# A fused decoder layer on eight cores: biases as three bf16 rows in one matmul, the mixture accumulated beside the experts, and twelve weight slots

**Trace summary.** The page is one execution under the profiler, slowest core; times in us unless marked ns, Lnnn a source line. Parts: engine busy times, 40 slices in busy tenths (PEclk is TensorE's granted clock), DMA queues, the critical chain, the costliest instruction groups (busy, mean ns, idle before and its releaser), DMA issues.

```text
span 812.2 us, 12443 instructions; the slowest of 8 cores (791.8 to 812.2 us)
## 1 busy us (share of the span) xinstructions
PE 677.4 (83%) x3808; PEld 444.1 (55%) x3808; DVE 547.4 (67%) x1532; ACT 329.3 (41%) x863; POOL 361.7 (45%) x912
## 2 busy tenths in 40 slices
PE   3999768888888888888889867866769888999998
PEld 0333457677667677767668732634534456423337
DVE  5698388999999999899998975375951648100000
ACT  1667423445444454455344415354157435111110
POOL 6122297788888888789887730400400020000000
PEclk9999987999999999899998969996789998886665
DMA  3122000000000000000000005026000051207510
GB/s 81 48 63 59 1 0 1 2 1 2 1 1 2 1 2 1 1 2 2 1 1 2 1 27 155 0 60 181 1 1 1 2 175 32 87 1 231 170 67 6
DMA packets 12577, 29.91 MB, mean 37 GB/s; under 512 B 2512, under 2 KB 9296, under 8 KB 10208
## 3 DMA queue, kind: packets, MB, share of 16 engines
q1 hardware_dynamic: 12512, 29.12, 11.9%
HBM read 28.99 MB, written 0.13 MB: 36 GB/s over the span
## 4 chain that ended last, share of the span: by engine, by line
PE 38%; POOL 20%; DVE 18%; issue 6%; ACT 5%; DMA 2%; SPq 0%; POOLq 0%; DVEq 0%; ACTq 0%
POOL scratch L450 6%; PE PS L1511 4%; PE PS L1080 4%; DVE scratch L1636 4%; PE PS L1090 4%; PE PS L1498 2%; PE PS L1399 2%; DVE scratch L1876 2%; DMA scratch<-w_down 2%; PE PS L1490 2%; PE PS L1224 2%; PE PS L1101 2%; PE PS L1444 2%; PE PS L1548 2%; PE PS L1387 1%
## 5 line engine op out<-in xcount | busy, mean ns | idle before, releaser
L1636 DVE TENSOR_TENSOR scratch<-scratch 128x96 f32<-128x96 f32 (+2 forms) x320 | 132.6, 431 | 4.6 <-POOL scratch L599 0.6
L1080 PE MATMUL PS<-scratch 128*128 128x128 f32 x512 | 72.1, 294 | 3.1 <-DVE scratch L1630 2.3
L1080 PEld LDWEIGHTS PS<-scratch 128*128 128x128 f32 x512 | 69.8, 212 | 5.5 <-issue 2.5
L767 ACT ACTIVATE scratch<-PS 128x128 f32<-128x128 f32 x126 | 28.4, 276 | 96.7 <-PE PS L1114 96.7
L1029 PE MATMUL PS<-xT,scratch 128*128 128x512 f32 x128 | 60.2, 616 | 3.8 <-ACT betaT L711 2.1
L450 POOL TENSOR_TENSOR scratch<-scratch,A 128x192 f32<-128x192 f32 (+2 forms) x90 | 61.2, 680 | 4.7
L1101 PE MATMUL PS<-scratch 128*128 128x72 f32 x252 | 42.1, 291 | 21.5 <-ACT scratch L767 21.5
L1608 DVE SCALAR_TENSOR_TENSOR scratch<-PS,cw,scratch 128x511 f32<-128x511 f32 (+2 forms) x72 | 48.4, 740 | 13.6 <-ACT scratch L731 13.2
L1101 PEld LDWEIGHTS PS<-scratch 128*128 128x128 f32 x252 | 34.6, 199 | 35.5 <-issue 35.5
L1114 PE MATMUL PS<-ident,scratch 128*128 128x128 f32 x126 | 27.5, 302 | 30.3 <-DVE scratch L1694 30.3
L1090 PE MATMUL PS<-scratch 128*128 128x128 f32 x256 | 46.3, 337 | 6.2 <-POOL scratch L583 6.2
(11 more groups left out here) (272 smaller groups left out, 1647.9 us busy)
## 6 DMA issues: line engine op xcount, KB each, us to landing
scratch<-w_gate_up SPq DMA_DIRECT2D x12, 1024.0 KB, 8.1
scratch<-w_qkva SPq DMA_DIRECT2D x32, 128.0 KB, 2.1
KQ<-w_gate_up SPq DMA_DIRECT2D x2, 1024.0 KB, 5.6
VO<-w_gate_up SPq DMA_DIRECT2D x2, 1024.0 KB, 7.0
scratch<-w_down SPq DMA_DIRECT2D x12, 128.0 KB, 9.3
kept<-w_o SPq DMA_DIRECT2D x1, 1024.0 KB, 8.0
kept<-slots SPq DMA_DIRECT2D x1, 1024.0 KB, 5.9
scratch<-w_gate SPq DMA_DIRECT2D x1, 768.0 KB, 5.2
```

The lines of the kernel that those rows point to most:

```text
L1080: ins = nc.tensor.matmul(PS[:, DOT_FIRST[m % 2], s * 2 * NP * C:(s + 1) * 2 * NP * C].rearrange("p (a t) -> p a t", t=C), pick[:, s, :], o ...
L1636: return nc.vector.tensor_tensor(out=out, in0=N[m % 3][:, s0:s0 + HALF, y, :, t0:t1].rearrange("p s n t -> p n t s"), in1=err.unsqueeze(2) ...
```

**Old kernel.**

- time, median of 3: 805.29 us (800.28 to 807.93)
- span of the profiled execution: 812.2 us (cores 791.8 to 812.2)
- PE busy, whole span: 677.4 us, 83%
- DVE busy, whole span: 547.4 us, 67%
- POOL busy, whole span: 361.7 us, 45%
- mean granted clock, cores 0 to 3 / 4 to 7: 0.881 / 0.906
- granted clock of core 1, 720 to 740 / 740 to 760 us: 0.81 / 0.60
- first expert matmul to last transfer: 710 to 812 us

**Computes.**

```python
x  = _layernorm(x, norm_g, norm_b)                        # 512 x 256
se = _layernorm(slot_embeds, slot_g, slot_b) * scale      # 16 x 64 x 256
logits   = einsum('bnd,esd->bnes', x, se)
dispatch = softmax(logits, axis=1)
combine  = softmax(logits.reshape(B, N, -1), axis=-1)
slots = einsum('bnd,bnes->besd', x, dispatch)
gate  = gelu(einsum('besd,edf->besf', slots, Wg) + bg)
up    = einsum('besd,edf->besf', slots, Wu) + bu
eout  = einsum('besf,efo->beso', gate * up, Wd) + bd
return einsum('bns,bso->bno', combine, eout)
```

**Modification.**

1. The biases of all 16 experts are loaded three times into three groups of 16 partitions. GpSimd splits each f32 bias into three bf16 parts, whose sum is taken as the bias. One bf16 matmul of 96 contraction rows, with a left side that picks the rows of the pair, adds them.
2. The outputs of two pairs are multiplied with the combine weights as soon as both are kept: two matmuls with 64 and 64 output partitions and 512 token columns, f32, accumulated over the loop in one PSUM bank. At the end VectorE copies the bank, and 4 matmuls with a 128x64 fold matrix add both halves and turn them to token rows.
3. There are 12 weight slots. Two experts are loaded during the scan, three after the gate projection, three after the cross-attention and four in routing; four more are loaded into the first four slots, gate and up weights apart from the down weights.

```diff
-WS = 8
+WS = 12
...
+        spare_kept = keep(EW)
+        bias_stage = key_mem[:, 0:BIAS]
+        expert_rows = wg_early.rearrange("p h k c -> p (h k c)").bitcast(BF16)
...
-        pair_rows = sb("pair_rows", [2, P])
+        bias_parts = sb("bias_parts", [96, BIAS], BF16)
+        fold = sb("fold", [P, DO])
...
-        bias_rows = [key_mem[0:2, 0:BIAS], Kf[0:2, EW:EW + BIAS], Vf[0:2, EW:EW + BIAS], xw_mem[0:2, 0:BIAS]]
-        we += [cut(EW), Kf[:, 0:EW], Vf[:, 0:EW]]
+        low_slot = cut(EW)
         assert at[0] <= attention_end
+        assert late_end + EW <= SCR
+        spare_scratch = scratch[:, late_end:late_end + EW]
+        by_keys, by_slots = (kept[:, q:q + EW] for q in (key_at, wo_at))
+        we = [spare_kept, spare_scratch] + we + [low_slot, by_keys, by_slots, Kf[:, 0:EW], Vf[:, 0:EW]]
+        combined_T = gel[:, 0]
...
+            def gate_up_weights(e):
+                sp.dma_start(wgu[e % WS], w_gate_up[e]).then_inc(pair_loaded[e % WS // 2], 16)
+
+            def down_weights(e):
+                landed = pair_loaded[e // 2] if e < WS else down_reloaded[(e - WS) // 2]
+                sp.dma_start(wdn[e % WS], w_down[e]).then_inc(landed, 16)
+
+            def expert(e):
+                gate_up_weights(e)
+                down_weights(e)
+
+            expert(0)
+            sp.wait_ge(decay_ones_ready, 2 * C)
+            expert(1)
...
+            sp.wait_ge(gate_projected, H)
+            for e in range(2, 5):
+                expert(e)
             sp.wait_ge(parts_projected, NT)
             sp.dma_start(se, slots).then_inc(slots_loaded, 16)
             sp.dma_start(gb, norm_gb.partition_broadcast(P)).then_inc(slots_loaded, 16)
 
-            sp.wait_ge(gate_projected, H)
-            for e in range(3):
+            sp.wait_ge(slots_turned, ET // 2)
+            for j in range(3):
+                sp.dma_start(bias_stage[32 * j:32 * j + E], biases.rearrange("q j c -> (q j) c")).then_inc(biases_loaded, 16)
+            sp.wait_ge(cross_added, NT)
+            for e in range(5, 8):
                 expert(e)
-            sp.wait_ge(cross_added, NT)
-            for e in range(3, 6):
-                expert(e)
+            sp.wait_ge(mixture_constants_ready, 5)
+            expert(8)
+            sp.wait_ge(logits_ready, ET)
+            expert(9)
             sp.wait_ge(logits_turned_ready, NT)
-            pair_biases(0)
-            expert(6)
-            pair_biases(1)
-            pair_biases(3)
+            expert(10)
             sp.wait_ge(dispatch_turned, 2 * NT)
-            expert(7)
-            pair_biases(2)
-
-            for q in range(2, PAIRS):
-                sp.wait_ge(expert_out_ready, q - 1)
-                if q + 2 < PAIRS:
-                    pair_biases(q + 2)
-                if 2 * (q + 2) < E:
-                    expert(2 * (q + 2))
-                    expert(2 * (q + 2) + 1)
+            expert(11)
+            for q in range((E - WS) // 2):
+                sp.wait_ge(gate_up_ready, q + 1)
+                for e in (WS + 2 * q, WS + 2 * q + 1):
+                    gate_up_weights(e)
+            for q in range((E - WS) // 2):
+                sp.wait_ge(down_ready, q + 1)
+                for e in (WS + 2 * q, WS + 2 * q + 1):
+                    down_weights(e)
...
+            pool.wait_ge(gate_projected, H)
+            me.link(nc.gpsimd.memset(expert_rows[0:96, :], 0.0))
+            for j in range(3):
+                nc.gpsimd.tensor_copy(expert_rows[32 * j:32 * j + E, :].rearrange("p (e c) -> p e c", e=E),
+                                      ident[32 * j:32 * j + E, 32 * j:32 * j + E].unsqueeze(2).to_broadcast([E, E, SL])
+                                      ).then_inc(mixture_constants_ready, 1)
+            pool.wait_ge(mixture_constants_ready, 3)
+            nc.gpsimd.tensor_tensor(out=fold[:, :], in0=ident[:, 0:DO], in1=ident[:, DO:2 * DO], op=ALU.add).then_inc(mixture_constants_ready, 1)
+
+            pool.wait_ge(mixture_constants_ready, 4)
+            pool.wait_ge(biases_loaded, 48)
+            part = [(bias_stage[32 * j:32 * j + E], bias_parts[32 * j:32 * j + E, :]) for j in range(3)]
+            for left, kept_part in part:
+                me.did(nc.gpsimd.tensor_copy(kept_part, left))
+            for done in (1, 2):
+                me.settle()
+                for left, kept_part in part[done:]:
+                    me.did(nc.gpsimd.tensor_tensor(out=left, in0=left, in1=kept_part, op=ALU.subtract))
+                me.settle()
+                for left, kept_part in part[done:]:
+                    me.did(nc.gpsimd.tensor_copy(kept_part, left))
+            me.settle()
+            nc.gpsimd.tensor_copy(part[0][1][:, 0:1], part[0][1][:, 0:1]).then_inc(mixture_constants_ready, 1)
...
+            pe.wait_ge(mixture_constants_ready, 5)
+
             def pair_bias(q, out, columns):
 
-                return nc.tensor.matmul(out, pair_rows[:, :], bias_rows[q % 4][:, columns], start=False, stop=True,
+                return nc.tensor.matmul(out, expert_rows[0:96, q * P:(q + 1) * P], bias_parts[:, columns], start=False, stop=True,
                                         skip_group_check=True)
 
             def gate_up(q):
 
                 wait(pe, hidden_ready, q - 1)
-                wait(pe, biases_loaded[q % 4], 16 * (q // 4 + 1))
-                for j in range(2):
-                    wait(pe, expert_loaded[(2 * q + j) % WS], 32 * (2 * q // WS + 1))
+                wait(pe, pair_loaded[q % (WS // 2)], 64 if 2 * q < WS else 96)
                 for y in range(2):
                     bank = 2 * (q % 2) + y
                     for k in range(KT):
 
             def down(q):
                 wait(pe, hidden_kept, q + 1)
-                wait(pe, expert_out_ready, q - 1)
+                wait(pe, expert_out_ready, q)
+                if 2 * q >= WS:
+                    wait(pe, down_reloaded[q - WS // 2], 32)
                 for f in range(FT):
                     for j in range(2):
-                        nc.tensor.matmul(PS[SL * j:SL * (j + 1), 6 + q % 2, 0:DO], hT[:, q % 2, f, SL * j:SL * (j + 1)],
+                        nc.tensor.matmul(PS[SL * j:SL * (j + 1), 6, 0:DO], hT[:, q % 2, f, SL * j:SL * (j + 1)],
                                          wdn[(2 * q + j) % WS][:, f, :], start=(f == 0), stop=False,
                                          tile_position=(0, SL * j), skip_group_check=True)
-                pair_bias(q, PS[:, 6 + q % 2, 0:DO], slice(2 * F, BIAS)).then_inc(down_ready, 1)
+                pair_bias(q, PS[:, 6, 0:DO], slice(2 * F, BIAS)).then_inc(down_ready, 1)
+
+            def combine(q):
+
+                wait(pe, expert_out_ready, q + 2)
+                for j in range(2):
+                    ins = nc.tensor.matmul(PS[DO * j:DO * (j + 1), 7, :], eo[:, q + j, :], EC[:, q + j, :], start=(q == 0),
+                                           stop=(q == PAIRS - 2), tile_position=(0, DO * j), skip_group_check=True)
+                ins.then_inc(pairs_combined, 1)
 
 
             gate_up(0)
                 if q > 0:
                     down(q - 1)
                 turn(q)
+                if q % 2 == 1 and q > 1:
+                    combine(q - 3)
             down(PAIRS - 1)
-
-            pe.wait_ge(expert_out_ready, PAIRS)
+            combine(PAIRS - 2)
+
             for n in range(NT):
-                wait(pe, mixture_added, n - 1)
-                for e in range(ET):
-                    ins = nc.tensor.matmul(PS[:, 6 + n % 2, 0:DO], EC[:, e, n * P:(n + 1) * P], eo[:, e, :],
-                                           start=(e == 0), stop=(e == ET - 1))
-                ins.then_inc(combined, 1)
+                pe.wait_ge(combined_kept, n // 2 + 1)
+                nc.tensor.matmul(PS[:, n, 0:DO], combined_T[:, n * P:(n + 1) * P], fold[:, :], start=True,
+                                 stop=True).then_inc(combined, 1)
...
-                nc.vector.tensor_copy(eo[:, q], PS[:, 6 + q % 2, 0:DO]).then_inc(expert_out_ready, 1)
+                nc.vector.tensor_copy(eo[:, q], PS[:, 6, 0:DO]).then_inc(expert_out_ready, 1)
 
             gated(0)
             for q in range(PAIRS):
                 expert_outputs(q)
 
             dve.wait_ge(combine_sum_ready, 1)
+            dve.wait_ge(hidden_ready, PAIRS)
+            dve.wait_ge(pairs_combined, PAIRS // 2)
+            for half in range(2):
+                t = slice(half * L // 2, (half + 1) * L // 2)
+                nc.vector.tensor_copy(combined_T[:, t], PS[:, 7, t]).then_inc(combined_kept, 1)
             for n in range(NT):
                 dve.wait_ge(combined, n + 1)
-                nc.vector.scalar_tensor_tensor(out=xt[:, n, 0:DO], in0=PS[:, 6 + n % 2, 0:DO], scalar=dN[:, n:n + 1],
+                nc.vector.scalar_tensor_tensor(out=xt[:, n, 0:DO], in0=PS[:, n, 0:DO], scalar=dN[:, n:n + 1],
```

More of the change, by code:

```diff
@@ L125, in decoder_layer @@
         own_s = sb("own_s", [P, C])
-        SCR = 22900
+        SCR = 22976
         KEPT = 11024
```

(12 more changed lines are left out.)

**Estimate beforehand.** The prediction took TensorE to bound the kernel from 710 us on. Slots 2, gate and up biases 16, down biases 2.5 and mixture 3.5 made 24 us, less 2 for the clock: 783 us, range 774 to 793 us.

**Outcome.** New time over old: 0.9537, so faster.

| | before | after |
|---|---|---|
| time, median of 4 | 803.79 us | 767.11 us (765.53 to 783.89) |
| ratio, 95% interval | | 0.9537 (0.9489 to 0.9585) |
| span of the profiled execution | 812.2 us (core 1) | 764.0 us (core 4) |
| cores of that execution | 791.8 to 812.2 us | 758.3 to 764.0 us |
| mean granted clock, cores 0 to 3 / 4 to 7 | 0.881 / 0.906 | 0.915 / 0.924 |

The change is 36.7 us faster, 4.6%. The forecast was 783 us with a range of 774 to 793 us, so the direction was right and the gain was larger than any the range allowed. In some executions the cores of one die have a lower granted clock and the time is some per cent longer (783.89 us above was one); a ratio given with an interval leaves such executions out, so it can differ from the quotient of the medians.

What follows compares the result with a forecast made beforehand.

Steps and rivals of the forecast that it cites:

- TensorE sets the end of the expert stage: From 710 us on, the chain of waits is almost only TensorE, so TensorE time saved comes off the end.
- Biases, 16 + 2.5 = 18.5 us: Gate and up biases fall from 23.0 to at most 7.1 us, 16 less; down's small bias matmuls give 2 to 3.
- Twelve slots, 2 us, because TensorE waits little for weights: Weight loads of the experts: the twelve slots by themselves bring some 2 us.
- Mixture beside the experts, net 3 to 4 us: At the end 13.9 us go; 3.4 to 5.5 us enter the loop and about 6 us stay at the end.
- The clock may fall because denser matmuls follow each other, 2 us off: TensorE's granted clock may fall with denser matmuls, so 2 us were taken off the summed gain of 24 us.
- GpSimd splits the biases in time: GpSimd's work on the biases should end before the affine step that routing needs.
- The way to a slower kernel: Expert loop all at 1.2 GHz, GpSimd some 15 us late for the affine step: about 815 us; slower by over 1%, 0.03.

**Why the gain was larger than predicted.**

The change took the kernel from 803.79 to 767.11 us; the forecast was 783 us, a gain of 22. The main cause of the gain is the one that was named: at the end of the kernel the chain is nearly all TensorE, and the f32 bias matmuls were its largest removable part, 27.3 us in core 1 before and 7.9 us in core 4 after. The main cause of the miss is the granted clock of TensorE. The forecast took 2 us off for a falling clock; the clock rose, and the gate and up matmuls, which were not changed, took 30.9 us in every core after, where they had taken 44.8 us in the slowest core before and 34.4 us in the fastest.

An estimate of the shares, with the terms from the two profiled cores and the total from the medians: waits 2.3, biases 19.4 and mixture 11.0 - 3.1 = 7.9 us make 29.6 of the 36.7 us, and 7.1 us are left for the matmuls that only the clock changed. Against the forecast's 2, 18.5, 3.5 and -2 us, the clock is 9.1 of the 14.7 us by which the gain was larger, and the mixture 4.4.

- **TensorE sets the end of the expert stage: right, with one thing overlooked.** After the change it is busy for 58.1 of the 60 us from 700 to 760 us, and the other engines remain far below it. But in the kernel before two loads of down weights, of 8.70 and 9.62 us, lay on the chain of core 1 too: TensorE waited little, and yet the loads had no room left.
- **Biases, 16 + 2.5 = 18.5 us: right in size.** Between the profiled cores they took 19.4 us less, of which some 6 us are the clock's, as a core at 1.00 spent 21.4 us on the f32 biases, not 27.3. With the bf16 biases alone the kernel took 0.979 (0.971 to 0.987) of the time, 17 us less. With the f32 biases put back into the change, 24 us were lost, an estimate across two chips. The term thus seems worth more in company: alone, the faster loop overtakes its weight loads, and the cores waited 7.9 us for weights in the mean where they had waited 3.2.
- **Twelve slots, 2 us, because TensorE waits little for weights: failed.** The 2 us were the waits of the kernel before in core 1, whose loop was slow enough to hide most of the loading. The profile before had the warning: cores 0 to 3, at the lower clock, waited 0 to 2.3 us, but cores 4 to 7, at the higher one, 3.2 to 7.2 us. With eight slots and their loads put back into the change, the kernel took 786.6 us where the change took 777.1 on the same chip, 9.5 us more. Core 0 then waited 9.7 us for weights, and after a wait of 4.67 us its clock was 0.50 for some 6 us. The change has no such wait: it has two pairs of experts more in SBUF or on the way before the loop, and only four experts are loaded in it, not eight. The Trainium skill, "TensorE: Matmul & The Clock Gate", section "HAM oscillation — how this bites in real kernels", says that a TensorE which waits for a DMA is throttled again and starts its next block cold. This trace agrees, with 1.00 ahead of the wait and 0.50 behind it.
- **Mixture beside the experts, net 3 to 4 us: too small.** With the old mixture put back the kernel took 784.9 us, 7.9 us more than the change on the same chip; with the new mixture alone it took 13 us less (7 to 19). What is left at the end was taken as 6 us beside the 13.9 us that went; but the store and the last additions were in the old end as well. From the last bias matmul of down to the end of the span it was 16.6 us before and 5.6 us after, 11.0 us less, and the three accumulations in the loop cost 3 x 1.01 us, as they run at 2.4 GHz, not 3.4 to 5.5 us. The old mixture ran at 1.2 GHz: even after a loop at 1.00 the clock fell to 0.50 within it.
- **The clock may fall because denser matmuls follow each other, 2 us off: wrong, and the step that cost most.** No row of the kernel before stood behind the 2 us. The clock rose, an estimated 9 us away from the forecast. With three more bf16 matmuls at each gate and up, so about the bias time of f32, the loop stayed at 1.00 on all eight cores and the kernel took 12 to 14 us more, near the 16 x 0.65 = 10.4 us of the matmuls themselves. What the runs show in place of density is three things. First, waits for weights: each of the 14 profiled cores that entered the loop at 1.00 with eight slots fell to 0.50 in or behind such a wait, and none of 36 with twelve slots fell in the loop. Second, f32 biases at 0.81: in two pairs of kernels that differ only in their biases (each pair across two chips), the gate and up matmuls of the cores at 0.81 took 39.6 to 42.6 us with f32, with falls to 0.50 for some 3 us and no wait, and 37.2 to 37.3 us with bf16, at a steady 0.81. Why it falls there is open. Third, the level of 0.81 itself: 37.2 us against 30.9 us at 1.00. In core 1 of the kernel before all three came together, 44.8 us: of its four falls to 0.50 in the loop two stood at a wait for weights (742 and 766 us) and two did not (756 and 780 us).
- **GpSimd splits the biases in time: right.** It ended 35.8 us before its next step.
- **The way to a slower kernel did not occur.** It needed 1.2 GHz through the whole loop and a late GpSimd; neither was there.

Leaving out one part costs 24 us (biases), 9.5 (slots) and 7.9 (mixture), together 41; each part alone gave 17, 5 and 13, together 35; the whole change gave 36.7 on the chip of the result and 37.7 on another. The biases and the slots seem worth more beside the other than alone, but the differences of the sums are within the spread of the single figures.

What stays open: the steady level of 0.81, which a core had with no wait for weights at all. In the kernel before cores 0 to 3 had it from 666 us on through most of the loop. With the change all eight cores had it for some 8 to 15 us, and it ended between 676 and 688 us on the chip of the result; but on another chip two cores of the changed kernel kept it through the loop and took 770 to 772 us beside 758 to 762. So a part of the lift of the clock on the chip of the result, up to the 6.3 us between 37.2 and 30.9 us, is not shown to be due to the change. A loop at 1.00 is no net gain by itself either: in three of the kernels the cores that had it by then had spent 620 to 680 us at 0.65 to 0.81. The same page of the Trainium skill, section "Seeing it yourself", says that a whole die goes to 13/16 of the clock (1.95 GHz) once a third core on it starts dense matmuls. The level of 0.81 is there in these traces, but it did not take the whole die: with the biases alone cores 2 and 3 had 0.81 and cores 0 and 1 of the same die 1.00 at the same time.

**What to carry to other kernels.**

Price a prefetch at the pace of the kernel after the change, not at that of the kernel before: waits of 3.2 us a core in the mean turned into 7.9 us when the loop lost its f32 biases (19.4 of 85.5 us), and a wait of 4.67 us was paid again in a stretch at 1.2 GHz. Read the waits of every core, since the faster ones show what a faster loop will wait for, and look for loads on the chain even where the waits are short. Read the unchanged matmuls of a stage: if their time differs between two stretches or two cores, the clock is a term of the sum of its own. When the end of a kernel is a row of small matmuls, fold them into the loop as wide ones, and compare the whole end with the whole new end, stores included.

**What the runs showed of the hardware.**

- A wait of 4.67 us was followed by about 6 us at 0.50. In core 4 of the kernel before the clock fell from 1.00 to 0.50 early in a wait of 1.44 us (731.6 to 733.0 us) and stayed there past 740 us:

```profile
730.00:732.00 2.00, 1.60 (x23) 1.23 (x22) 0.82 (x2) 0.96 (x2) 0.00 (x0) 0.99 0.81 323
732.00:734.00 2.00, 0.96 (x4) 0.40 (x6) 0.00 (x0) 0.23 (x1) 0.00 (x0) 0.50 0.64 75
734.00:740.00 6.00, 6.00 (x14) 1.48 (x12) 0.00 (x0) 0.00 (x0) 0.00 (x0) 0.50 0.95 328
```

- A stretch in which TensorE is recorded as busy all the time can still lose the clock. f32 matmuls of 64 columns with a load of 128x128 weights each ran at 0.50 for 11 us, ahead of which the loop had 1.00; the four folding matmuls of the same shape, right behind one wide accumulation, did not. And with f32 biases of 2 rows, cores at 0.81 fell to 0.50 for some 3 us at a time (core 6 with the twelve slots alone, 742 and 752 us), where no core did so without a wait when the biases were bf16.
- 48 more bf16 matmuls of 96 rows and 512 columns cost some 12 us on the fastest cores, about 0.25 us each, where one f32 matmul of 2 rows and 512 columns took 1.05 us at the same clock of 1.00.
